# Broadcasting the decay maxima by four transfers of eight heads, or by two of sixteen, in a gated xattn + MoE-LoRA block

## Chip, cores and metric

One core of a Trainium2 chip runs the kernel. The metric is device time in microseconds (us) of one execution, lower is better.

## What is computed

The input is x (32 x 128 x 512) with a context of the same shape. Per batch element, with 16 heads of 32:

```python
ig = (concat(q,k,v) @ Wi + bi);  fg = (concat(q,k,v) @ Wf + bf)      # q = layernorm(x), k = v = context
log_f_cum = concat([0, cumsum(log_sigmoid(fg))])
log_D = tril(log_f_cum[s] - log_f_cum[t]) + ig[t]
D = exp(log_D - max_log_D)                                            # max over t, per row s
C = (q k^T / sqrt(32)) * D
h = (C / max(|C.sum()|, exp(-max_log_D))) @ v;  hn = headwise_norm(h) * ln_scale
x1 = x + tanh(g_xattn) * hn
y  = sum over the top 2 of 8 experts: w_k * FFN_with_LoRA_k(layernorm(x1))   # 512 -> 2048 -> 512, gelu
out = x1 + tanh(g_ffn) * y
```

## The kernel before

The kernel works on 16 pairs of batch elements (256 tokens each). A pipeline over t = -2 .. 16 overlaps three pairs: the FFN of pair t (eight steps i = 0..7, each 256 of the 2048 hidden columns), the end of the FFN of pair t-1, the attention of pair m = t+1 and the normalisation and gates of pair p = t+2. t = -2, -1, 0 and 14, 15, 16 are written out, t = 1 .. 13 is a loop. Each engine has its own hand-written list of instructions, and semaphores join them. The order on each engine is that of its `body(t)`; nothing is planned by a scheduler.

The decay matrix D of the attention needs, for each head, the running maximum M over tokens along the free axis of all 128 partitions. This is how it gets there, in the part that the change touches:

- VectorE, at the end of t-1 (i = 7): it copies the gate sums into `aT` (L788), scans the maximum into `MT` (L792; 32 rows, one for each head of the two elements, of 128 tokens), adds into `FM` (L797), and writes `acol` (L800).
- SyncE, `spread_m`: writes `MT` to the DRAM tensor `mscr` (L281, 16 KB), waits for it, then reads `mscr` back, broadcast over the 128 partitions, into the tile `decay` (L286), in two transfers b = 0, 1 of sixteen heads (8 KB for each partition, 1 MB each). Behind them on the same queue stand `xres` (L314) and `kin` (L261), 512 KB each, then `vin`, which waits for GpSimd.
- ScalarE, i = 0 of t: `em` (L497, an exp that needs only `FM`), then `decays(m, (0, 1))`: sixteen exps (L464), one for each head of the first element, in place in `decay`, with the column of `acol` as bias; then `zs` (L504), a copy of what TensorE transposed for the LoRA branch, then the gelus of the FFN. The exps of units 2 and 3 come later, at i = 2, eight and eight, around a copy.
- A unit j is eight heads of `decay` (`unit(j)`, L170 ff.); GpSimd cuts each unit to its triangle (L335) once the unit's exps are done, and VectorE multiplies it into the scores (L603) from i = 3 on.
- TensorE, i = 0 of t: base products of the first two FFN steps, one piece of the FFN of t-1, the transposes of `zsp` (L967) for which `zs` waits, another piece, and then the LoRA products `hid<-zs,b1w`, which wait for ScalarE's `zs`. Behind them stand transposes of `pe_` (L981), which GpSimd makes (L368) from VectorE's router, and everything of the FFN that follows.

How ScalarE waits before the change:

```python
half = m_bc[js[0] // 2]
act.wait_ge(half.sem, half.at(m, 16))       # once for the sixteen exps of units 0 and 1
```

Of the kernel before, what the change touches and what calls it, by code (L numbers as in the profile page):

```python
# [11 lines left out]
P = 128  # L12
# [16 lines left out]
def past(n):  # L29

    return not isinstance(n, int) or n >= 0
# [8 lines left out]
def flamingo_kernel(nc, x, ctx_tok, ctx_T, gx, gf, wgate, bgate, lnscale, w1t, w2t, b1c, b2, a1r, br, b1lo, a2t, b2lo,  # L40
# [4 lines left out]
    NH = wgate.shape[2] // 2  # L45
# [19 lines left out]
    with ExitStack() as ctx:  # L65
        def sb(name, shape, dt=F32):
            return ctx.enter_context(nc.sbuf_tensor(name, shape, dt))

        def cnt(name, per):
            return Count(ctx.enter_context(nc.semaphore(name)), per)  # L70
# [46 lines left out]
        decay = sb("decay", [P, 2, NH, P])  # L117
# [33 lines left out]
        mscr = nc.dram_tensor("mscr", (HB, P), F32, kind="Internal").ap()  # L151
# [10 lines left out]
        w_hi, w_lo = cnt("w_hi", 0), cnt("w_lo", 0)  # L162

        m_wr, st_o = cnt("m_wr", 16), cnt("st_o", 16)
        m_bc = [cnt(f"m_bc{b}", 16) for b in range(2)]
        passed = cnt("passed", 0)

        c_pool, c_dve, c_act = cnt("c_pool", 0), cnt("c_dve", 0), cnt("c_act", 0)
# [7 lines left out]
        mx_d = cnt("mx_d", 4)  # L176
# [4 lines left out]
        qk_p, c_d, c_hi, c_lo = cnt("qk_p", 8), cnt("c_d", 8), cnt("c_hi", 8), cnt("c_lo", 8)  # L181
# [25 lines left out]
        for c in range(4):  # L207
            n = FC // 4
# [24 lines left out]
        def unit(j):  # L233
            return decay[:, j // 2, 8 * (j % 2):8 * (j % 2) + 8, :]

        def steps(eng, body):

            body(-2)
            body(-1)
            body(0)  # L240
            with eng.Fori(1, NP - 2) as t:
                body(t)
            body(NP - 2)
            body(NP - 1)
            body(NP)

        def ok(n):
            return not isinstance(n, int) or 0 <= n < NP


        @block.sync
        def _(sp):
            def load_x(n):
                if past(n - 1):
                    sp.wait_ge(q_nd.sem, q_nd.at(n - 1, 2))
                sp.dma_start(xin[:, :, :], x_d[n]).then_inc(ld_x.sem, 16)

            def load(n):
                if past(n - 1):
                    sp.wait_ge(cp_k.sem, cp_k.at(n - 1, 2))  # L260
                sp.dma_start(kin[:, :, :], k_d[n]).then_inc(ld_k.sem, 16)  # L261
                if past(n - 1):
                    sp.wait_ge(cp_v.sem, cp_v.at(n - 1, 2))
                sp.dma_start(vin[:, :, :], v_d[n]).then_inc(ld_v.sem, 16)

            def weights(j):
                if j >= SB:
                    sp.wait_ge(w_hi.sem, sum(parts[:j - SB + 1]))
                    sp.wait_ge(w_lo.sem, sum(parts[:j - SB + 1]))
                for src, p0, p1, c0, c1_ in jobs[j][0]:  # L270
                    dst = stage[j % SB][p0:p1, c0:c1_]
                    if len(src.shape) == 3:
                        dst = dst.rearrange("p (a b) -> p a b", b=src.shape[2])
                    sp.dma_start(dst, src).then_inc(ld_w[j % SB].sem, 16)

            def spread_m(n):

                sp.wait_ge(mx_d.sem, mx_d.at(n, 3))
                if past(n - 1):
                    sp.wait_ge(m_bc[1].sem, m_bc[1].at(n - 1, 16))  # L280
                sp.dma_start(mscr, MT[:, :]).then_inc(m_wr.sem, 16)  # L281
                sp.wait_ge(m_wr.sem, m_wr.at(n, 16))
                for b in range(2):
                    if past(n - 1):
                        sp.wait_ge(c_d.sem, c_d.at(n - 1, 4 * b + 4))
                    sp.dma_start(decay[:, b, :, :].rearrange("p h s -> p (h s)"),  # L286
                                 mscr[b * NH:(b + 1) * NH, :].rearrange("h s -> (h s)").partition_broadcast(P))\
                        .then_inc(m_bc[b].sem, 16)

            def body(t):  # L290
                u_, m, p = t - 1, t + 1, t + 2
                if isinstance(t, int) and t == -2:
                    load_x(0)
                    load(0)
                    sp.dma_start(wg, wgate).then_inc(ld_c.sem, 16)
                    sp.dma_start(bg[:, :], bgate.partition_broadcast(P)).then_inc(ld_c.sem, 16)
                    sp.dma_start(tg[:, 0:1], gx.partition_broadcast(P)).then_inc(ld_c.sem, 16)
                    sp.dma_start(tg[:, 1:2], gf.partition_broadcast(P)).then_inc(ld_c.sem, 16)
                    sp.dma_start(lnsg[:, :], lnscale.partition_broadcast(P)).then_inc(ld_c.sem, 16)
                    sp.dma_start(b2g[:, :], b2.partition_broadcast(P)).then_inc(ld_c.sem, 16)  # L300
                    sp.dma_start(brb[:, 0, :], br.partition_broadcast(P)).then_inc(ld_c.sem, 16)
                    sp.dma_start(brb[:, 1, :], br.partition_broadcast(P)).then_inc(ld_c.sem, 16)
                    sp.dma_start(b1s[:, :], b1c).then_inc(ld_c.sem, 16)
                    for j in range(5):
                        weights(j)
                    return
                if ok(p):
                    load_x(p)
                if ok(m):
                    spread_m(m)  # L310

                    if past(m - 1):
                        sp.wait_ge(po_d[1].sem, po_d[1].at(m - 1, 9))
                    sp.dma_start(xres[:, :, :], x_d[m]).then_inc(ld_r.sem, 16)  # L314
                if ok(p):
                    load(p)
                if isinstance(t, int) and t == -1:
                    for j in range(5, len(jobs)):
                        weights(j)
                if ok(u_):  # L320
                    sp.wait_ge(y_d.sem, y_d.at(u_, 2))
                    sp.dma_start(o_d[u_], xoo[:, 2:4, :]).then_inc(st_o.sem, 16)
            steps(sp, body)
            sp.wait_ge(st_o.sem, 16 * NP)
# [87 lines left out]
        def _(act):  # L412
# [41 lines left out]

            def decays(m, js):

                half = m_bc[js[0] // 2]
                act.wait_ge(half.sem, half.at(m, 16))
                if js[0] == 0:
                    act.wait_ge(mx_d.sem, mx_d.at(m, 4))  # L460
                for j in js:
                    for h in range(8):
                        d = unit(j)[:, h, :]
                        last = act.activation(d, d, ACT.Exp, bias=acol[:, 8 * j + h:8 * j + h + 1], scale=-1.0)  # L464
                    last.then_inc(dec_a.sem, 1)
# [16 lines left out]
            def body(t):  # L482
# [4 lines left out]
                for i in range(NS):  # L487
                    if i == 0:
                        if ok(u_):
                            gelu(u_, NS - 1, True)  # L490
                            hi(u_, NS - 1)
                        if ok(m):

                            if past(m - 1):
                                act.wait_ge(em_p.sem, em_p.at(m - 1, 1))
                            act.wait_ge(mx_d.sem, mx_d.at(m, 4))
                            act.activation(em[:, :], FM[:, :], ACT.Exp, scale=-1.0).then_inc(em_a.sem, 1)  # L497
                            decays(m, (0, 1))
                        if ok(t):

                            act.wait_ge(z_p.sem, z_p.at(t, 1))
                            if past(t - 1):
                                act.wait_ge(del_p.sem, del_p.at(t - 1, NS))
                            act.activation(zs[:, :, :].rearrange("p a b -> p (a b)"),  # L504
                                           R[1][:, 0:T].bitcast(F16)[:, 0:2 * T], ACT.Copy).then_inc(z_s.sem, 1)
                            act.preload_act_table_set("gelu_apprx_tanh_and_others")
# [40 lines left out]
                    if i == 2 and ok(m):  # L547
                        decays(m, (2,))
                    if i >= 1 and ok(t):
                        hi(t, i - 1)  # L550
                    if i == 2 and ok(m):
                        decays(m, (3,))
# [574 lines left out]
```

## Time and profile before

| | us |
|---|---|
| median of 3 runs | 1282.55 |
| lowest, highest | 1280.14, 1287.09 |
| the profiled execution's own time | 1283.17 |
| its span, first to last instruction | 1281.3 |
| TensorE busy in it | 1110.1 (87%) |
| VectorE busy | 1019.9 (80%) |
| ScalarE busy | 819.3 (64%) |
| GpSimd busy | 363.5 (28%) |

The profile is of one execution. The span is what the trace shows; the execution's own time is 1.9 us longer. Times in the trace count from the span's start. One turn of the pipeline takes some 75 us (`mscr<-MT` is issued at 613.71 in one turn and at 688.57 in the next). No engine is busy all the time, so busy shares alone don't say what an edit is worth.

### The profile page before, as it was taken

How to read it: one execution, taken by the hardware profiler on the slowest of the kernel's cores; microseconds unless marked ns; L12 is line 12 of the kernel's file. 1: busy time of each engine (PE TensorE's matmuls, PEld its weight loads, DVE VectorE, ACT ScalarE, POOL GpSimd, SP SyncE). 2: the span in 40 equal slices, each digit the busy share in tenths (PEclk: the TensorE clock that was granted, in tenths of full speed). 3: DMA queues.
4: the chain of work that ended last, by engine and by line, in shares of the span. 5: the costliest groups of instructions: out<-in, count | busy, mean ns of one | idle time of the engine just before them, and what ended most of it. 6: DMA issues, size and time to landing. Idle time of an engine off the chain costs nothing.

```text
span 1281.3 us, 33034 instructions
## 1 busy us (share of the span) xinstructions
PE 1110.1 (87%) x12496; PEld 814.2 (64%) x12496; DVE 1019.9 (80%) x1986; ACT 819.3 (64%) x1816; POOL 363.5 (28%) x263
## 2 busy tenths in 40 slices
PE   2149999999898999999899998989899999989997
PEld 1036766666676666667666666766666676666764
DVE  4596978789797878979788897978789797877854
ACT  2647676666757666676766667666665767666442
POOL 3143322312332241233224123322412333230300
PEclk9999999999999999999999999999999999999999
DMA  7812030301203031020303002030300203020000
GB/s 254 271 54 84 19 133 18 116 33 42 89 16 131 16 115 33 36 95 16 131 16 115 33 32 99 16 131 16 115 33 29 103 16 131 0 83 18 1 18 17
DMA packets 38165, 87.41 MB, mean 68 GB/s; under 512 B 5744, under 2 KB 14576, under 8 KB 33392
## 3 DMA queue, kind: packets, MB, share of 16 engines
q1 hardware_dynamic: 38128, 86.91, 19.0%
q8 instruction: 24, 0.39, 0.1%
q14 instruction: 13, 0.11, 0.0%
HBM read 78.25 MB, written 8.65 MB: 68 GB/s over the span
## 4 chain that ended last, share of the span: by engine, by line
ACT 29%; DVE 29%; PE 16%; issue 14%; DMA 9%; POOL 1%; DVEq 1%; SPq 1%; ACTq 0%; POOLq 0%
ACT decay L464 10%; PE hid L858 7%; ACT hid L421 6%; DMA decay<-mscr 5%; PE y L858 5%; ACT gv_h L443 4%; DVE hid L586 4%; DVE hid L584 4%; DVE gv_l L591 2%; ACT C_h L475 2%; DMA mscr<-MT 2%; DVE Ct L603 2%; DVE x L645 2%; DVE uc L641 2%; DVE st L630 2%
## 5 line engine op out<-in xcount | busy, mean ns | idle before, releaser
L858 PE MATMUL hid<-xT_h,w_h 128*128 128x256 f16 x1024 | 280.2, 274 | 18.4 <-ACT hid L421 16.6
L858 PE MATMUL hid<-xT_l,w_h 128*128 128x256 f16 x1024 | 279.8, 273 | 0.0
L858 PE MATMUL hid<-xT_h,w_l 128*128 128x256 f16 x1024 | 279.8, 273 | 0.0
L421 ACT ACTIVATE hid<-hid,b1s 128x256 f32<-128x256 f32 x512 | 207.1, 474 | 69.6 <-PE hid L858 43.8
L858 PE MATMUL y<-w_h,gv_l 128*128 128x512 f16 x512 | 194.6, 380 | 0.0
L858 PE MATMUL y<-w_l,gv_h 128*128 128x512 f16 x512 | 194.0, 379 | 0.0
L858 PE MATMUL y<-w_h,gv_h 128*128 128x512 f16 x512 | 194.0, 379 | 0.0
L858 PE MATMUL u_lora<-a,gv_h 128*128 128x128 f16 x1024 | 163.5, 220 | 35.0 <-DVE gv_l L588 21.6
L441 ACT ACTIVATE gv_h<-hid 128x512 f16<-128x512 f32 x128 | 80.3, 627 | 169.3 <-DVE hid L584 169.2
L464 ACT ACTIVATE decay<-decay,acol 128x128 f32<-128x128 f32 x512 | 154.5, 387 | 34.6 <-DMA decay<-mscr 34.4
L858 PE MATMUL u_lora<-a,gv_l 128*128 128x64 f16 x1024 | 161.1, 193 | 0.0
L607 DVE TENSOR_TENSOR C_l<-Ct,C_h 128x512 f16<-128x512 f32 x128 | 110.3, 903 | 43.1 <-ACT C_h L475 39.6
L858 PE MATMUL hid<-zs,b1w_h 128*128 128x256 f16 x512 | 122.7, 274 | 24.3 <-ACT zs L504 22.4
L401 POOL TENSOR_TENSOR st<-st,mhalf 128x16 f32<-128x16 f32 x32 | 102.6, 3205 | 123.1 <-DVE st L632 123.1
L858 PEld LDWEIGHTS u_lora<-a,gv_l 128*128 128x128 f16 x1024 | 95.8, 98 | 61.8
L335 POOL TENSOR_SCALAR_AFFINE_SELECT decay<-decay 128x1024 f32<-128x1024 f32 x64 | 69.9, 1101 | 225.4 <-ACT decay L464 225.4
L475 ACT ACTIVATE C_h<-Ct 128x512 f16<-128x512 f32 x128 | 76.3, 628 | 83.8 <-DVE Ct L603 83.8
L858 PEld LDWEIGHTS u_lora<-a,gv_h 128*128 128x128 f16 x1024 | 95.0, 98 | 53.6 <-DVE gv_l L588 29.6
L588 DVE TENSOR_TENSOR gv_l<-hid,gv_h 128x512 f16<-128x512 f32 x128 | 96.8, 756 | 38.5 <-ACT gv_h L441 37.8
L858 PEld LDWEIGHTS hid<-xT_h,w_h 128*128 128x128 f16 x1024 | 100.3, 98 | 36.4 <-ACT hid L421 25.8
L858 PE MATMUL hid<-zs,b1w_l 128*128 128x256 f16 x512 | 122.0, 273 | 0.0
L858 PEld LDWEIGHTS hid<-xT_l,w_h 128*128 128x128 f16 x1024 | 100.4, 98 | 14.9
(187 smaller groups left out, 2632.3 us busy)
## 6 DMA issues: line engine op xcount, KB each, us to landing
decay<-mscr SPq DMA_DIRECT2D x32, 1024.0 KB, 5.6
xin<-in_x SPq DMA_DIRECT2D x16, 512.0 KB, 3.5
kin<-in_ctx_T SPq DMA_DIRECT2D x16, 512.0 KB, 8.5
vin<-in_ctx_tok SPq DMA_DIRECT2D x16, 512.0 KB, 3.4
xres<-in_x SPq DMA_DIRECT2D x16, 512.0 KB, 7.5
out<-xoo SPq DMA_DIRECT2D x16, 512.0 KB, 2.8
hid<-in_w1t SPq DMA_DIRECT2D x2, 1024.0 KB, 6.0
xoo<-in_w2t SPq DMA_DIRECT2D x2, 1024.0 KB, 7.1
```

Of the source, the lines that this page charges most:

```text
L335: pool.affine_select(out=d, in_=d, compare_op=ALU.is_ge, fill=0.0, base=0, pattern=[[0, 8], [1, P]], channel_multiplier=-1).then_inc(dec_g ...
L401: pool.tensor_tensor(st[:, 5, hs], st[:, 4, hs], mhalf[:, hs], ALU.pow).then_inc(po_g[b].sem, 1)
L421: act.activation(hid[:, int(second), i % 2, k * T:(k + 1) * T], H[i % 2][:, k * T:(k + 1) * T], ACT.Gelu_apprx_tanh, bias=b1s[:, 2 * i + k ...
L441: act.activation(gv[0][:, i % 2, 1, :], hid[:, 1, i % 2, :], ACT.Copy).then_inc(hi_a.sem, 1)
L443: act.activation(gv[0][:, i % 2, 0, :], hid[:, 0, i % 2, :], ACT.Copy).then_inc(hi_a.sem, 1)
L464: last = act.activation(d, d, ACT.Exp, bias=acol[:, 8 * j + h:8 * j + h + 1], scale=-1.0)
L475: act.activation(Cs[0][:, r % 4], Ct[:, r % 2], ACT.Copy).then_inc(c_hi.sem, 1)
L584: tt(h1.rearrange(pair, k=2), h1.rearrange(pair, k=2), bc2(rb[:, :]), ALU.mult).then_inc(v_d_.sem, 1)
L586: tt(h0, h0, h1, ALU.add).then_inc(g_d_.sem, 1)
L588: tt(gv[1][:, i % 2, 1, :], h1, gv[0][:, i % 2, 1, :], ALU.subtract).then_inc(lo_d.sem, 1)
L607: tt(Cs[1][:, r % 4], Ct[:, r % 2], Cs[0][:, r % 4], ALU.subtract).then_inc(c_lo.sem, 1)
L858: return pe.matmul(out_, l, r, start=start, stop=stop, skip_group_check=True)
```

## The change

M is read back by four transfers of eight heads (4 KB for each partition, 512 KB each), one for each unit, each with a semaphore of its own. Before the eight exps of each unit ScalarE waits for that unit's transfer. The bytes moved, the exps and every other instruction stay. The write to `mscr` now waits for the fourth transfer of the turn before, where it waited for the second.

```diff
-        m_bc = [cnt(f"m_bc{b}", 16) for b in range(2)]
+        m_bc = [cnt(f"m_bc{j}", 16) for j in range(4)]
@@ sync, spread_m
-                    sp.wait_ge(m_bc[1].sem, m_bc[1].at(n - 1, 16))
+                    sp.wait_ge(m_bc[3].sem, m_bc[3].at(n - 1, 16))
                 sp.dma_start(mscr, MT[:, :]).then_inc(m_wr.sem, 16)
                 sp.wait_ge(m_wr.sem, m_wr.at(n, 16))
-                for b in range(2):
+                for j in range(4):
                     if past(n - 1):
-                        sp.wait_ge(c_d.sem, c_d.at(n - 1, 4 * b + 4))
-                    sp.dma_start(decay[:, b, :, :].rearrange("p h s -> p (h s)"),
-                                 mscr[b * NH:(b + 1) * NH, :].rearrange("h s -> (h s)").partition_broadcast(P))\
-                        .then_inc(m_bc[b].sem, 16)
+                        sp.wait_ge(c_d.sem, c_d.at(n - 1, 4 * (j // 2) + 4))
+                    sp.dma_start(unit(j).rearrange("p h s -> p (h s)"),
+                                 mscr[8 * j:8 * j + 8, :].rearrange("h s -> (h s)").partition_broadcast(P))\
+                        .then_inc(m_bc[j].sem, 16)
@@ scalar, decays
-                half = m_bc[js[0] // 2]
-                act.wait_ge(half.sem, half.at(m, 16))
-                if js[0] == 0:
-                    act.wait_ge(mx_d.sem, mx_d.at(m, 4))
                 for j in js:
+                    act.wait_ge(m_bc[j].sem, m_bc[j].at(m, 16))
+                    if j == 0:
+                        act.wait_ge(mx_d.sem, mx_d.at(m, 4))
                     for h in range(8):
```

On SyncE, in the loop, the read-back and what stands behind it read so before (`m_wr`, `c_d`, `po_d1`, `cp_k` are semaphores):

```order
L285 ISA [waits m_wr]
L286 DMA decay<-mscr 128x2048 [waits c_d]
L285 REGISTER_ALU
L286 DMA decay<-mscr 128x2048 [waits c_d]
L313 ISA
L314 DMA xres<-in_x 128x2x512
```

and so now:

```order
L285 ISA [waits m_wr]
L286 DMA decay<-mscr 128x1024 [waits c_d] x2
L285 REGISTER_ALU
L286 DMA decay<-mscr 128x1024 [waits c_d] x2
L313 ISA
L314 DMA xres<-in_x 128x2x512
```

Two more transfers are issued ahead of `xres` and `kin`; their order is the same.

On ScalarE, in the loop, from `em` to `zs`, before:

```order
L497 ACTIVATE em<-FM 32x128 [waits mx_d]
L458 ISA
L464 ACTIVATE decay<-decay,acol 128x128 [waits mx_d,m_bc0]
L464 ACTIVATE decay<-decay,acol 128x128 x15
L501 ISA
L504 ACTIVATE zs<-ring 128x512 [waits del_p,z_p]
```

and now:

```order
L496 ACTIVATE em<-FM 32x128 [waits mx_d]
L458 ISA
L463 ACTIVATE decay<-decay,acol 128x128 [waits mx_d,m_bc0]
L463 ACTIVATE decay<-decay,acol 128x128 x7
L463 ACTIVATE decay<-decay,acol 128x128 [waits m_bc1]
L463 ACTIVATE decay<-decay,acol 128x128 x7
L500 ISA
L503 ACTIVATE zs<-ring 128x512 [waits del_p,z_p]
```

The ninth exp carries a wait that it did not have; no instruction moved.

## Rows read from the trace of the kernel before

**Rows 1.** The chain that ended last, around one turn (start us, us, what)
```profile
613.32 0.29 DVE FM L797
613.71 1.40 DMA mscr<-MT
615.21 4.70 DMA decay<-mscr
...
624.71 0.48 ACT zs L504
```
**Rows 2.** ScalarE in that turn (start us, us, instruction, xcount, idle before, releaser)
```profile
618.20 0.31 ACT L497 ACTIVATE em<-FM 32x128 f32<-32x128 f32 x1
619.93 4.79 ACT L464 ACTIVATE decay<-decay,acol 128x128 f32<-128x128 f32 x16 [1.42 <-DMA decay<-mscr]
```
**Rows 3.** What L464 waited for, 140 to 1130 us (us in all, times)
```profile
  DMA decay<-mscr: 17.9, 13
```
**Rows 4.** SyncE's queue in that turn
```profile
615.21 0.82 SPq L286 DMA_DIRECT2D decay<-mscr  x2
616.29 0.39 SPq L314 DMA_DIRECT2D xres<-in_x  x1
616.78 0.47 SPq L261 DMA_DIRECT2D kin<-in_ctx_T  x1
```
**Rows 5.** Issue to landing, 606 to 632 us: the `decay` tile, then the DMA view
```profile
DMA to landing us min/median/max: 4.7/5.7/6.8
...
xres<-in_x SPq DMA_DIRECT2D x1, 512.0 KB, 7.5
kin<-in_ctx_T SPq DMA_DIRECT2D x1, 512.0 KB, 8.4
```
**Rows 6.** DMA issues, page section 6 (count, KB each, median us to landing)
```profile
xin<-in_x SPq DMA_DIRECT2D x16, 512.0 KB, 3.5
...
mscr<-MT SPq DMA_DIRECT2D x16, 16.0 KB, 1.4
```
**Rows 7.** ScalarE at other turns: four of the loop, then t = 14, -1, 0
```profile
545.08 4.79 ACT L464 ACTIVATE decay<-decay,acol 128x128 f32<-128x128 f32 x16 [1.16 <-DMA decay<-mscr]
...
694.62 4.79 ACT L464 ACTIVATE decay<-decay,acol 128x128 f32<-128x128 f32 x16 [1.26 <-DMA decay<-mscr]
...
994.04 4.79 ACT L464 ACTIVATE decay<-decay,acol 128x128 f32<-128x128 f32 x16 [0.90 <-DMA decay<-mscr]
...
1068.44 4.78 ACT L464 ACTIVATE decay<-decay,acol 128x128 f32<-128x128 f32 x16 [0.97 <-DMA decay<-mscr]
...
1143.85 4.78 ACT L464 ACTIVATE decay<-decay,acol 128x128 f32<-128x128 f32 x16 [1.99 <-DMA decay<-mscr]
...
35.31 4.78 ACT L464 ACTIVATE decay<-decay,acol 128x128 f32<-128x128 f32 x16 [9.87 <-DMA decay<-mscr]
...
97.03 4.79 ACT L464 ACTIVATE decay<-decay,acol 128x128 f32<-128x128 f32 x16 [4.60 <-DMA decay<-mscr]
103.42 0.60 ACT L504 ACTIVATE zs<-ring 128x512 f16<-128x512 f16 x1 [1.60 <-PE ring L967]
```
**Rows 8.** TensorE in the turn of Rows 1
```profile
622.49 0.39 PE L967 MATMUL ring<-identh,zsp 128*128 128x128 f16 x4
...
625.25 0.28 PE L858 MATMUL hid<-zs,b1w_h 128*128 128x256 f16 x1 [1.55 <-ACT zs L504]
...
626.13 0.38 PE L981 MATMUL ring<-ident,pe_ 128*128 128x128 f32 x2
```
**Rows 9.** GpSimd in that turn
```profile
620.80 3.36 POOL L368 TENSOR_TENSOR pe_<-euler,ex 128x18 f32<-128x18 f32 x1 [11.68 <-DVE rt L691]
...
626.13 2.14 POOL L335 TENSOR_SCALAR_AFFINE_SELECT decay<-decay 128x1024 f32<-128x1024 f32 x2
```
**Rows 10.** VectorE in that turn
```profile
628.94 0.42 DVE L716 COPY uv<-u_lora 128x256 f32<-128x256 f32 x1 [2.68 <-PE y L858]
...
640.46 1.25 DVE L588 TENSOR_TENSOR gv_l<-hid,gv_h 128x512 f16<-128x512 f32 x1 [1.73 <-ACT gv_h L441]
```

## The prediction

> **What bounds the kernel now.** I read the chain that ended last first, because no engine is busy all the time. At the start of every turn the chain leaves the compute engines and goes through DRAM: VectorE's FM, the 16 KB write of M (1.40 us), the broadcast back (4.70 us), the sixteen exps, ScalarE's zs [rows 1]. So here the time from the broadcast's issue to its landing is time of the kernel, and an edit on it counts in full until something else is late. Second, ScalarE's own timeline: it ends em at 618.51, has nothing else to do, and waits 1.42 us for the transfer before the first exp at 619.93; the sixteen exps take 4.79 us [rows 2]. Over the thirteen turns of the loop that wait sums to 17.9 us, and nothing but the transfer ends it [rows 3]. This sum is the ceiling for the loop: if unit 0 were there at once, em's end would still hold the exps.
>
> Third, TensorE, which says what is late next. Its LoRA products stand idle for zs for 1.55 us, from 623.70 to 625.25; the transposes that zs also needs are over at 622.88 [rows 8]. zs starts with the end of the exps, so an earlier end of the exps is passed on to TensorE up to about 1.5 us, a little over the 1.42 us that ScalarE can gain.
>
> **How long a transfer of half the size takes.** No row shows the 512 KB broadcast, so I bound it. The two 1 MB broadcasts are issued from 615.21 on, 0.82 us for both [rows 4], so the second goes out some 0.45 us behind the first; they take 4.7 and 6.8 us to land [rows 5]: the first is there at 619.9, the second at about 622.45. The spacing, 2.5 us for 1 MB, is the transfer proper; the rest of the 4.7 us is paid once. xres and kin, 512 KB each and right behind on the queue, land at 616.29 + 7.5 = 623.8 and 616.78 + 8.4 = 625.2 [rows 4, 5]: 1.4 us for 512 KB. Thus transfers of one queue come in one after the other, the fixed part overlapped, and half of the first megabyte should be there 1.25 to 1.4 us sooner, 3.3 to 3.45 us after its issue. The nearest whole row agrees: xin, 512 KB from DRAM to 128 partitions, lands in 3.5 us [rows 6]. From below: if everything above the 1.4 us of the 16 KB write [rows 6] scaled with the bytes, it would be 1.4 + 3.3/2 = 3.05 us; then em's end, 3.30 us after the issue [rows 2, 4], would take over and the whole 1.42 us would go. I take 3.45 us, a gain of 1.25 us, since it rests on the spacing of this very transfer; ends 3.05 and 3.7.
>
> **The parts of the change, for one turn.**
> - Unit 0's exps start 1.25 us sooner, at 618.7. They end after half of 4.79 us, at 621.1.
> - Unit 1's transfer lands when the first megabyte lands now, at 619.9. That is 1.2 us ahead of its exps, so the new wait on the ninth exp ends at once and costs nothing. All sixteen end 1.25 us sooner, at 623.47. That is after the transposes at 622.88, so zs follows the exps as now, and TensorE starts its products 1.25 us sooner, with 0.3 us of idle time left.
> - Units 2 and 3 land at about 622.5, and their exps come at i = 2, over ten us later. Free.
> - Two more issues on SyncE, 0.41 us each, push xres and kin back by 0.8 us at the queue. Ahead of them the same 2 MB moves, so they land where they do now or up to 0.8 us later. xres is read at i = 6, kin by GpSimd only after the scores. Free. If that cover were gone, it would be 0.8 us a turn.
> - The next issue to mscr waits for the fourth broadcast, some 70 us old. Free.
>
> **What stands still while the chain moves up.** GpSimd's pe_ ends at 624.16 whatever the exps do [rows 9]; TensorE asks for it at 626.13 now [rows 8], and at 624.9 then. It holds by 0.7 us. GpSimd's two triangle cuts run to 628.27 [rows 9] and stay there, while VectorE's six small steps on uv start at 627.7 in place of 628.94 [rows 10], so 0.6 us of them comes under the cut. Such an overlap can hurt: at 640.46 L588 took 1.25 us [rows 10]. Here that would delay work for which ScalarE waits on TensorE anyway. I take nothing, and price it as a rival.
>
> **The sum.** In the loop each turn gains the smaller of 1.25 us and its wait. Three turns waited less, 1.16, 0.90 and 0.97 us, the next smallest is 1.26 [rows 7]: 10 x 1.25 + 3.03 = 15.5 us. At t = 14 the wait is 1.99 us [rows 7], the gain 1.25. At t = -1 the exps at 35.31 ended a wait of 9.87 us for the DMA [rows 7], and ScalarE's and VectorE's conversions of the weights hang on them: 1.25. At t = 0 the exps waited 4.60 us, but zs then waits 1.60 us more, for TensorE [rows 7]: nothing. In all 18.0 us.
>
> The profiled execution took 1283.17 us (span 1281.3 and 1.9 around it), so it would take 1265.2. The median of the runs shown is 0.6 us lower, so I forecast **1264.6 us**, 1.4% less. With the ends of the transfer's time: at 3.05 us the waits go entirely, 17.9 + 1.65 + 1.65 = 21 us, 1261.5; at 3.7 us a gain of 1.0 in fifteen turns, some 15 us, 1267.5.
>
> **Rivals.**
> 1. *The small transfers don't overlap.* If each 512 KB took its whole 3.5 us [rows 6] behind the one before, unit 1 would land 7.0 us after the issue, at 622.2; unit 0's exps end at 621.1, so ScalarE stands for 1.1 us at the new wait and ends the sixteen at 624.6, where it does now (624.72). Nothing is gained: 1282 us. The spacing of 1.4 us of xres and kin speaks against it. This is where a rule bears on the case. The Trainium skill (DMA: Bandwidth & Descriptors, "Rules for kernel authors") asks for at least 1 MiB per DMA for the highest bandwidth, which this change gives up. By that rule the halves lose rate, and the end would be that of this rival; by the spacing of the rows they don't, and the sum above stands. I hold with the rows, but keep the case: 5 in 100.
> 2. *The transfers share the 16 engines instead of queueing*, so that all four land together, near where the second lands now, 7.2 us after the issue. Then unit 0 is 2.5 us later than today, fifteen turns lose 2.5 us each, up to 37 us: 1320 us. It decides as soon as unit 0 needs more than 4.7 us. Against it: the two transfers of today are 2.5 us apart though their issues are 0.45 apart [rows 4, 5]. 5 in 100.
> 3. *Part of the gain is given back behind zs*: the triangle cut stretches VectorE's steps, or pe_ or zsp is late in some turns. 0.4 us in thirteen turns costs 5 us: 1270 us. 13 in 100. That all of it is given back, by a wait that I don't see, 4 in 100.
> 4. The forecast: 73 in 100.
>
> **Range and chances.** A measurement of this kernel can tell about 0.5% (6.4 us) from no change. Forecast and rival 3 are faster, 86 in 100; rival 1 and a full give-back are the same, 9; rival 2 is slower, 5. The range takes in both ends of the transfer's time and rival 3, with one us for the spread of the median: 1260.0 to 1272.5.
>
> **What would show it.** Right: unit 0's broadcast takes 3.3 to 3.5 us from issue to landing; ScalarE's wait before the exps sums to about 2 us over the loop in place of 17.9; no idle time before the ninth exp; TensorE's wait for zs falls from 1.55 us to 0.3; a turn takes 1.2 us less. Wrong: a first landing above 4 us, idle time of more than 0.3 us at the ninth exp, or exps that are 1.25 us earlier in a turn that is no shorter.

## The result, and the profile after

| | before | changed |
|---|---|---|
| median | 1283.36 us (4 runs) | 1273.67 us (4 runs, 1273.5 to 1273.88) |
| ratio to before | | 0.9923, 95% interval 0.99 to 0.9947 |
| span of the profiled execution | 1281.3 us | 1271.8 us |

The kernel is faster, by 0.8%, and the whole interval lies under 1: 9.7 us where 18 were forecast. The time lies outside the range (1260.0 to 1272.5), so the size was wrong. The profile tells in which term.

The same turn of the loop in the changed kernel: SyncE's queue, then ScalarE, then TensorE (start us, us, instruction, count, idle before and its releaser).

```profile
610.71 1.77 SPq L286 DMA_DIRECT2D decay<-mscr  x4
612.76 0.50 SPq L314 DMA_DIRECT2D xres<-in_x  x1
613.46 0.39 SPq L261 DMA_DIRECT2D kin<-in_ctx_T  x1
```

```profile
613.69 0.31 ACT L496 ACTIVATE em<-FM 32x128 f32<-32x128 f32 x1
614.60 4.78 ACT L463 ACTIVATE decay<-decay,acol 128x128 f32<-128x128 f32 x16 [0.60 <-DMA decay<-mscr]
619.29 0.57 ACT L503 ACTIVATE zs<-ring 128x512 f16<-128x512 f16 x1
```

```profile
617.98 0.39 PE L966 MATMUL ring<-identh,zsp 128*128 128x128 f16 x4
619.92 0.28 PE L857 MATMUL hid<-zs,b1w_h 128*128 128x256 f16 x1 [0.73 <-ACT zs L503]
...
620.80 0.38 PE L980 MATMUL ring<-ident,pe_ 128*128 128x128 f32 x2
```

The sixteen exps still run without a pause (4.78 us, as in [rows 2]), so the ninth exp's new wait costs nothing; in none of the thirteen turns is there idle time before it. They start 614.60 - 610.71 = 3.89 us after the issue, where they started 4.72 us after it [rows 2, 4]. TensorE's wait for zs fell by the same 0.8 us, from 1.55 [rows 8] to 0.73. What could have been late behind zs was not: GpSimd's `pe_` is there at 619.63, ahead of TensorE's use of it at 620.80, and VectorE's first small step on uv takes the 0.42 us that it took before [rows 10].

```profile
616.28 3.35 POOL L368 TENSOR_TENSOR pe_<-euler,ex 128x18 f32<-128x18 f32 x1 [11.66 <-DVE rt L690]
623.61 0.42 DVE L715 COPY uv<-u_lora 128x256 f32<-128x256 f32 x1 [1.87 <-PE y L857]
```

Over the thirteen turns of the loop, what ScalarE waited for before the exps:

```profile
  DMA decay<-mscr: 10.0, 13
```

It was 17.9 us [rows 3], so 7.9 us are gone. From the first write of M in the loop to the one at t = 14 the kernel before took 1136.99 - 164.50 = 972.49 us, the changed one 1127.74 - 163.03 = 964.71: 7.8 us less. What was taken off the wait arrived whole in the length of the turns.

The waits of the loop's turns [rows 7] now lie between 0.60 and 1.16 us. This is the longest, then t = 14 and t = -1:

```profile
243.22 4.78 ACT L463 ACTIVATE decay<-decay,acol 128x128 f32<-128x128 f32 x16 [1.16 <-DMA decay<-mscr]
...
1134.34 4.78 ACT L463 ACTIVATE decay<-decay,acol 128x128 f32<-128x128 f32 x16 [1.72 <-DMA decay<-mscr]
...
36.05 4.78 ACT L463 ACTIVATE decay<-decay,acol 128x128 f32<-128x128 f32 x16 [10.13 <-DMA decay<-mscr]
```

**One number carries the rest of this text**: the time from the issue of unit 0's broadcast to the first exp, as the mean over the thirteen turns of the loop, worked out for each kernel from the rows of the issue and of the first exp. Before: 4.68 us (4.20 to 5.02). Changed: 4.07 us (3.89 to 4.46). Forecast: 3.45. em's end holds the exps until about 3.3 us, so nothing below that can be seen in it.

### The profile page after: what moved, and what is told of

It reads as the page before. It is cut to its first block, busy times and chain, and to the rows that moved or that the text cites. A ratio compares the mean times of both kernels' runs of the same rounds, so it can differ in the third digit from the quotient of the medians.

```text
span 1271.8 us, 33066 instructions
## 1 busy us (share of the span) xinstructions
PE 1109.5 (87%) x12496; PEld 813.8 (64%) x12496; DVE 1020.1 (80%) x1986; ACT 819.9 (64%) x1816; POOL 363.9 (29%) x263
## 4 chain that ended last, share of the span: by engine, by line
ACT 29%; DVE 29%; PE 16%; issue 15%; DMA 8%; POOL 1%; SPq 1%; DVEq 1%; ACTq 0%; POOLq 0%
ACT decay L463 10%; PE hid L857 7%; ACT hid L421 6%; DMA decay<-mscr 5%; PE y L857 5%; ACT gv_h L443 4%; DVE hid L585 4%; DVE hid L583 4%; DVE gv_l L590 2%; ACT C_h L474 2%; DMA mscr<-MT 2%; DVE Ct L602 2%; DVE x L644 2%; DVE uc L640 2%; DVE st L629 2%
```

## The experiments

Each experiment ran on one chip with the kernel before beside it; ratios are to that. Eighteen kernels ran, e1 to e18. e1, e4, e5, e6, e9, e13, e14 and e16 ran once, so their times are rough, and the text rests on their traces; the others ran four times or more. They fall in three groups: who slows the first transfer, what other sizes do, and where the pieces lie in DRAM.

### Is it the transfer itself, its followers, or its source?

**e1_alone**: unit 0's broadcast has the queue for itself.

```diff
                         .then_inc(m_bc[j].sem, 16)
+                    if j == 0:
+                        sp.wait_ge(m_bc[0].sem, m_bc[0].at(n, 16))
```

> The changed kernel, but SyncE waits for unit 0's transfer to land before it issues the other three. In the changed kernel unit 0's exps start 3.9 to 4.5 us after the issue where I forecast 3.45. Theory A (the transfers issued behind unit 0's slow it while it runs): alone, it lands as forecast, 3.2 to 3.6 us after the issue, and its exps start at 3.4 to 3.6. Theory B (a 512 KB broadcast costs 3.9 us or more by itself, since its fixed part is larger than the spacing suggests): it stays at 3.9 to 4.1 us. Either way unit 1's exps now wait for a transfer issued some 4 us late, so the kernel is slower than the changed one: a turn grows by 1 to 1.5 us, some 1285 to 1300 us in all.

Measured: 3.76 us, 1304.12 us in all (one run). In the turn whose broadcast is issued at 623.98, the first eight exps and the next eight:

```profile
627.77 2.45 ACT L465 ACTIVATE decay<-decay,acol 128x128 f32<-128x128 f32 x8 [0.49 <-DMA decay<-mscr]
631.77 2.45 ACT L465 ACTIVATE decay<-decay,acol 128x128 f32<-128x128 f32 x8 [1.55 <-DMA decay<-mscr]
```

Between the theories: the followers cost unit 0 some 0.3 us (3.76 against 4.07), half of what is to be explained. The time in all was worse than I had said, as the second wait came to 1.5 to 2.0 us in every turn.

**e4_rows**: the same four transfers, reading a weight tensor's rows.

```diff
-                                 mscr[8 * j:8 * j + 8, :].rearrange("h s -> (h s)").partition_broadcast(P))\
+                                 w1t.rearrange("(p a) f -> p (a f)", p=P)[:, 1024 * j:1024 * j + 1024])\
-  ... ACT.Exp, bias=acol[:, 8 * j + h:8 * j + h + 1], scale=-1.0)
+  ... ACT.Exp, bias=mhalf[:, h:h + 1], scale=-1.0)
```

> The changed kernel with the four transfers reading 4 KB rows of a weight tensor, other bytes for each partition, in place of the same 4 KB for all 128 (the exps then work on these numbers with a constant bias, so the decay matrix and the output are left wrong; sizes, order and waits are the same). Theory C (128 reads of the same 4 KB crowd one spot of DRAM and that is why the first is slow): the first lands at 3.3 to 3.6 us. If the source doesn't matter (A or B): 3.9 to 4.1 us as in the changed kernel, time within 3 us of it.

Measured: 3.55 us, 1266.65 us in all (one run; 1285.88 before on that chip).

```profile
609.79 4.78 ACT L463 ACTIVATE decay<-decay,mhalf 128x128 f32<-128x128 f32 x16 [0.25 <-DMA decay<-in_w1t]
```

This is the landing and the gain (19 us) that I had forecast. So the working from the spacing was sound for a plain 512 KB load, and something in the broadcast from mscr was not.

**e5_before_rows**: the same exchange of source in the kernel before (two transfers of 8 KB rows, bias likewise).

> The kernel before, its two 1 MB transfers reading 8 KB rows of a weight tensor, other bytes for each partition, in place of the same 8 KB for all (the exps then work on these numbers with a constant bias, so the decay matrix and the output are left wrong). If 128 reads of one place cost something at 1 MB too (theory C in general form), the first lands 0.3 to 0.6 us sooner than in the kernel before, exps at 4.1 to 4.4 us after the issue, and the time falls by 4 to 8 us. If the harm belongs to the 4 KB transfers alone, it stays at 4.5 to 4.8 us and the time within 2 us of before.

Measured: 4.83 us, 1282.81 us in all (1282.94 before). No gain, a little worse than 4.68. At 1 MB, in pieces of 8 KB, the broadcast is no slower than a plain load; of the two sizes compared, it costs something in the one of 4 KB only.

**e6_one_row**: as e4_rows, but each transfer broadcasts one 4 KB row, `w1t[j:j + 1, 0:1024]`.

> As e4_rows, but every one of the four transfers broadcasts one 4 KB row of the weight tensor to the 128 partitions (again other data under the exps, a constant bias, and a wrong output). It tells whether e4_rows is fast because its partitions read different bytes or because it doesn't read mscr, which was written 1.4 us earlier. Theory C (same address): exps at 3.9 to 4.1 us after the issue, as in the changed kernel. Rival D (the fresh write to mscr slows the reads behind it): 3.5 to 3.6 us, as in e4_rows.

Measured: 3.71 us; ten of the thirteen turns at 3.54 to 3.72, three at 4.04 to 4.11. Reading one address for all 128 partitions is thus not the cause, my theory C fell, and D (the fresh write) was next.

**e9_old_row**: as the changed kernel, but the broadcasts read `mold`, a tensor like mscr, written once at the start.

```diff
+                    sp.dma_start(mold, ident[0:HB, :]).then_inc(ld_old.sem, 16)     # at t = -2
-                                 mscr[8 * j:8 * j + 8, :]....partition_broadcast(P))\
+                                 mold[8 * j:8 * j + 8, :]....partition_broadcast(P))\
```

> As the changed kernel, but the four transfers broadcast from a second internal DRAM tensor of mscr's size, written once at the start (from the identity's first 32 rows) and never again; mscr is still written and waited for in every turn. The exps work on these numbers with a constant bias, so decay and output are left wrong; the start is some 5 us longer for the extra write. Rival D (the fresh write slows the reads of mscr): exps at 3.5 to 3.7 us after the issue, as when one old row of a weight tensor was broadcast (3.71 in the mean). If the place or kind of the tensor matters and not the write: 3.9 to 4.1 us, as in the changed kernel.

Measured: 4.08 us, just as the changed kernel. The write has nothing to do with it; D fell too.

### Other sizes

`CUTS` lists the heads of each transfer, and the exp of a transfer's first head carries its wait:

```diff
-                for j in range(4):
+                for k, (h0, h1) in enumerate(CUTS):
...
+                    sp.dma_start(decay[:, :, :, :].rearrange("p b h s -> p (b h s)")[:, h0 * P:h1 * P],
+                                 mscr[h0:h1, :].rearrange("h s -> (h s)").partition_broadcast(P))\
+                        .then_inc(m_bc[k].sem, 16)
```

**e2_8_8_16** (`[(0, 8), (8, 16), (16, 32)]`):

> Three transfers in place of four: eight, eight and sixteen heads. Theory A (followers slow the first): the number of followers falls by one, so if the harm comes from how many are issued, the first lands 0.1 to 0.3 us sooner than in the changed kernel and the time falls to 1269 to 1272 us. If it comes from the packets of 4 KB, or from the first transfer alone (theory B), the landing of the first stays at 3.9 to 4.1 us in most turns and the time at 1273 to 1275 us.

**e3_4_4_8_16**, and once more as **e12_4_4_8_16_again**:

> Four transfers of four, four, eight and sixteen heads: the first is 256 KB. If landing time is a fixed part plus bytes at the rate of the spacing (0.6 us for 256 KB), the first lands 0.6 us sooner than the 512 KB one, at 3.3 to 3.5 us after its issue, which is where em ends on ScalarE, and the loop loses nearly all its wait: 0.6 us a turn less, but the second piece may then hold the fifth exp for 0.1 to 0.6 us. Time 1265 to 1272 us. If the first stretch of any burst is slow whatever its size (theory B), the first lands at 3.6 to 3.9 us and the time is 1270 to 1275 us.

> Four, four, eight and sixteen heads once more, on the same chip as the two others: ratio 0.986 to 0.989, exps 3.2 to 3.4 us after the issue.

**e7_changed_again**, the changed kernel on the chip of e5, e6 and e8:

> The changed kernel once more, to have it on the same chip as the others: a ratio of 0.991 to 0.994 to the kernel before, exps 4.0 to 4.1 us after the issue in the mean over the loop.

**e8_4_12_16** (`[(0, 4), (4, 16), (16, 32)]`):

> Three transfers of four, twelve and sixteen heads: 256 KB first, then the rest of the first element. The first lands before em ends, as in the kernel with four, four, eight and sixteen (3.3 us). The twelve heads land with the first megabyte, at 4.6 to 5.0 us; four exps from 3.3 on end at 4.6, so the fifth waits 0 to 0.4 us in each turn. If so the time is that of the four pieces within 3 us, ratio 0.986 to 0.990. If fewer but larger transfers escape the slow stretch (packets of 6 KB), it is up to 2 us better; if the second piece is slowed like the 512 KB one was, the fifth exp waits 0.5 us or more and the ratio is 0.990 to 0.993.

**e10_4444_16** (four of four heads, one of sixteen) and **e11_eight_of_4**:

> Five transfers: four of four heads, one of sixteen. Theory E (what stands behind a transfer on the queue, and the size of its packets, moves the slowest of the 16 engines, and with it the landing): 4 + 4 + 8 + 16 had its first landing at 3.3 us and then some waits at the ninth exp. With the third piece halved the ninth exp should wait 0.1 us or less in most turns, ratio 0.984 to 0.988. Against it: a fifth issue of 0.42 us; if the number of issues is what counts, waits at the fifth or ninth exp grow to 0.3 us or more and the ratio is 0.989 to 0.993.

> Eight transfers of four heads, 2 KB for each partition. The first element's pieces land as with four of four and one of sixteen, since only what is far behind differs: same ratio within 0.002. SyncE issues for 3.4 us, xres and kin go out some 2 us later than in the changed kernel, and nobody waits for them. If packets of 2 KB lower the rate of the whole queue, or xres becomes late, the kernel is slower than with five transfers by 2 us or more.

| kernel | heads of each transfer | issue to first exp | waits for `decay` in the loop | ratio (95% interval) |
|---|---|---|---|---|
| before | 16, 16 | 4.68 us | 17.9 us | 1 |
| changed | 8, 8, 8, 8 | 4.07 | 10.0 | 0.9923 (0.99 to 0.9947) |
| e7, the same again | 8, 8, 8, 8 | 3.98 | 8.8 | 0.9932 (0.9915 to 0.9948) |
| e2 | 8, 8, 16 | 4.16 | 11.3 | 0.9935 (0.9918 to 0.9951) |
| e3 | 4, 4, 8, 16 | 3.32 | 2.8 | 0.9874 (0.9858 to 0.9891) |
| e12, the same again | 4, 4, 8, 16 | 3.28 | 2.0 | 0.9867 (0.9844 to 0.989) |
| e8 | 4, 12, 16 | 3.83 | 19.6 | 1.0038 (1.0025 to 1.0052) |
| e10 | 4, 4, 4, 4, 16 | 3.33 | 4.8 | 0.9912 (0.9889 to 0.9935) |
| e11 | 4 x 8 | 3.31 | 1.4 | **0.9847** (0.9821 to 0.9872) |

(The waits are what ended ScalarE's idle time before its exps between 140 and 1125 us.) e3 and e12 answered to what was expected of them, and e7 nearly (3.98 us, where 4.0 to 4.1 was expected). e2, e8, e10 and e11 did not: e11 was to have the ratio of e10 within 0.002 and is 0.0065 lower. e8 begins with the same 256 KB as e3, and its first landing is 0.5 us later. What stands behind it differs: one transfer of twelve heads in place of four and eight. This is the turn whose broadcast is issued at 620.46:

```profile
624.26 1.28 ACT L466 ACTIVATE decay<-decay,acol 128x128 f32<-128x128 f32 x4 [0.51 <-DMA decay<-mscr]
626.27 3.62 ACT L466 ACTIVATE decay<-decay,acol 128x128 f32<-128x128 f32 x12 [0.73 <-DMA decay<-mscr]
```

In e10, where sixteen heads stand behind the four small pieces, the fourth piece is late in three of the thirteen turns, such as this one, 0.90 us of idle time before the thirteenth exp. In e11, where four heads stand behind them, it is late in none (the second block):

```profile
538.50 3.61 ACT L466 ACTIVATE decay<-decay,acol 128x128 f32<-128x128 f32 x12
543.01 1.28 ACT L466 ACTIVATE decay<-decay,acol 128x128 f32<-128x128 f32 x4 [0.90 <-DMA decay<-mscr]
```

```profile
610.39 4.77 ACT L466 ACTIVATE decay<-decay,acol 128x128 f32<-128x128 f32 x16
```

e10 begins with the same 256 KB as e12 and has more small pieces behind it, and on the same chip it is 5 us slower. Its waits are 2.8 us longer over the loop; the rest of the 5 us is not explained.

The trace also records the packets of the 16 DMA engines. I took the completion write of each of the 16 engines for unit 0's transfer, from the first packet of the burst on, in the mean of the thirteen turns. In single turns that I followed, the first exp came 1.32 to 1.37 us after the *last* of the sixteen:

| kernel | first engine done | last engine done | apart |
|---|---|---|---|
| before (1 MB) | 2.88 us | 3.34 us | 0.46 us |
| changed | 1.99 | 2.71 | 0.72 |
| e1_alone | 1.35 | 2.28 | 0.93 |
| e4_rows | 1.67 | 2.18 | 0.51 |
| e3 (256 KB, 256 KB behind it) | 0.95 | 1.89 | 0.94 |
| e8 (256 KB, 768 KB behind it) | 1.10 | 2.48 | 1.38 |

A transfer has landed when its slowest engine is done. The Trainium skill (DMA: Bandwidth & Descriptors, "Why a DMA increments its semaphore by 16 and not by 1") says that a transfer runs on up to 16 engines that finish independently and that only the full 16 means that all data has landed; these records agree, with 0.5 to 1.4 us between the first and the last. Half the bytes took 0.9 us off the first engine and 0.6 off the last. A transfer's neighbours on the queue change how far the last one trails: that is shown by e3 against e8, one kernel, in which the size and the row length of what follows change together. Why, isn't.

### Where the pieces lie in DRAM

e6 read one row in each transfer and was fast, e9 did the same from another tensor and was slow. The difference that I followed: e6's rows lie 8 KB apart, e9's, like mscr's, follow each other every 4 KB.

**e13_old_spaced**: e9 with `mold` twice as long and the pieces 8 KB apart (`mold[16 * j:16 * j + 8, :]`).

> As e9_old_row (a second internal DRAM tensor, written once, read by all four transfers, constant bias, decay and output left wrong), but the four rows of 4 KB lie 8 KB apart, as the rows of the weight tensor did in e6_one_row. Rival F (neighbouring 4 KB pieces of one place slow each other: units 0 and 1 are read side by side by engines that have drifted apart): exps at 3.6 to 3.8 us after the issue. Rival G (where or what the tensor is decides, not the spacing): 4.0 to 4.1 us, as in e9_old_row.

**e14_one_row_adjacent**: e6 with the pieces adjacent (`w1t[j // 2, 1024 * (j % 2):1024 * (j % 2) + 1024]`).

> As e6_one_row (one 4 KB row of a weight tensor broadcast by each transfer, constant bias, decay and output left wrong), but the four pieces follow each other without a gap, as in mscr. Rival F: 4.0 to 4.1 us. Rival G: 3.7 us, as in e6_one_row.

Measured: e13 3.52 us (e9: 4.08), e14 4.09 us (e6: 3.71). The waits in the loop, e13, then e14:

```profile
  DMA decay<-mold: 3.1, 12
```

```profile
  DMA decay<-in_w1t: 10.3, 13
```

The place makes the difference, in either tensor, in both directions. Then whole kernels.

**e15_apart**: unit 0's piece 8 KB ahead of the others, M written by two transfers.

```diff
-                sp.dma_start(mscr, MT[:, :]).then_inc(m_wr.sem, 16)
+                sp.dma_start(mscr[0:8, :], MT[0:8, :]).then_inc(m_wr.sem, 16)
+                sp.dma_start(mscr[16:40, :], MT[8:32, :]).then_inc(m_w2.sem, 16)
```

> A whole kernel again: the changed one, with unit 0's 4 KB of M 8 KB away in DRAM from the next piece. M is written by two transfers (8 heads, then 24), SyncE waits for the first before unit 0's broadcast and for the second before unit 1's. Units 1, 2 and 3 stay adjacent. If the adjacency of unit 0's piece to unit 1's, read just behind it, is what costs (rival F), its exps start 3.5 to 3.7 us after the issue, the loop's waits fall from 10 to about 4 us, and the ratio is 0.985 to 0.989. If it is the adjacency of the later pieces, or if the second write gets in the way, 3.9 to 4.1 us and 0.991 to 0.995.

**e16_old_first_apart**: the same places, read from the old tensor, with one write.

> As e13_old_spaced (old tensor, constant bias, decay and output left wrong), but only unit 0's piece stands apart; units 1, 2 and 3 are adjacent, as in e15_apart, and M is written by one transfer. If unit 0's own distance to its neighbour is enough, exps at 3.5 to 3.7 us, and e15_apart failed for its second write. If the later pieces matter too, 3.9 to 4.1 us.

**e17_two_copies**: M written whole to two places 16 KB apart, units 0 and 2 read from the one, 1 and 3 from the other. **e18_multiples_of_8k**: the same with 20 KB.

```diff
+                sp.dma_start(mscr[0:HB, :], MT[:, :]).then_inc(m_wr.sem, 16)
+                sp.dma_start(mscr[HB:2 * HB, :], MT[:, :]).then_inc(m_w2.sem, 16)        # e18: HB + 8
```

> A whole kernel: M is written twice, whole, to two places 16 KB apart; units 0 and 2 are read from the first copy, 1 and 3 from the second, so that no two of the four pieces are closer than 8 KB. SyncE waits for the first write before unit 0 and for the second before unit 1. If spacing is what counts and the second write costs little, exps at 3.5 to 3.7 us, the loop's waits fall to 3 to 5 us, ratio 0.985 to 0.989. If the second write spoils it, as I suspect of e15_apart, 3.9 us or more and 0.991 to 0.994.

> As e17_two_copies, a whole kernel, with the second copy of M 20 KB behind the first in place of 16 KB, so that all four pieces begin at a multiple of 8 KB from the tensor's start (0, 24, 8 and 32 KB), as they did in e6_one_row and e13_old_spaced, and not in e17_two_copies (0, 20, 8, 28). If where the pieces begin is what counts, exps at 3.5 to 3.7 us, the loop's waits 3 to 5 us, ratio 0.985 to 0.989. If the second write is what spoils it, as in e17_two_copies: 3.9 to 4.1 us, 0.991 to 0.994.

| kernel | where the four pieces begin, KB | issue to first exp | ratio (95% interval) |
|---|---|---|---|
| changed | 0, 4, 8, 12 | 4.07 us | 0.9923 (0.99 to 0.9947) |
| e9 (old tensor) | 0, 4, 8, 12 | 4.08 | |
| e14 (weights) | 0, 4, 8, 12 | 4.09 | |
| e15 | 0, 8, 12, 16 | 4.07 | 0.9918 (0.9901 to 0.9934) |
| e16 (old tensor) | 0, 8, 12, 16 | 4.10 | |
| e17 | 0, 20, 8, 28 | 4.00 | 0.9915 (0.9894 to 0.9936) |
| e6 (weights) | 0, 8, 16, 24 | 3.71 | |
| e13 (old tensor) | 0, 8, 16, 24 | 3.52 | |
| e18 | 0, 24, 8, 32 | 3.59 | 0.9904 (0.9885 to 0.9923) |

e15 gained nothing, and e16 says that its second write was not to blame. e17 has every piece at least 8 KB from the next and is slow, so the distance (rival F) is not what counts; e18 differs from it by 4 KB in where units 1 and 3 begin, and is fast:

```profile
610.74 4.78 ACT L467 ACTIVATE decay<-decay,acol 128x128 f32<-128x128 f32 x16
```

In this turn the exps start 0.1 us after em's end, less idle time than the view marks. So in these nine kernels the exps start 3.52 to 3.71 us after the issue, near the forecast of 3.45, where all pieces begin at multiples of 8 KB of their tensor, and 4.00 to 4.10 us where one or more of them doesn't, whether the tensor is fresh or old, internal or an input. These are means: e6 has three turns over 4.0 us and e18 one, and e16 has nine turns at 3.74 to 3.94 and four at 4.50 to 4.81.

Unit 0's own piece begins at 0 in all nine. What differs is where the pieces behind it begin, so the difference comes by the followers, as in e1, and the two findings need not be two costs. (Why e18, at 3.59, is a little under the 3.76 of e1 is open.) The 16 engines say the same. Counted from the issue, and not from the first packet as in the table above, the first of them was done with unit 0's transfer after 2.7 to 2.8 us in e6, e13, e15, e16 and e18, where unit 1 begins at a multiple of 8 KB, as in e1, where nothing follows (2.80). It was done at 3.25 to 3.31 us in the changed kernel, e9, e14 and e17, where unit 1 begins at an odd multiple of 4 KB. e4_rows reads plain rows at the offsets 0, 4, 8 and 12 KB and is fast (3.55), so it takes a broadcast.

The early first landing is paid for by the later ones. From the issue of unit 0's transfer to each landing, in the mean over the loop:

| kernel | first | second | third | fourth |
|---|---|---|---|---|
| before | 4.66 us | 7.28 us | | |
| changed | 4.05 | 5.45 | 6.82 us | 8.30 us |
| e14 | 4.07 | 5.42 | 6.88 | 8.38 |
| e13 | 3.50 | 5.57 | 7.70 | 10.09 |
| e6 | 3.69 | 5.70 | 7.73 | 10.29 |
| e18 | 3.56 | 5.60 | 7.59 | 10.04 |
| e4_rows | 3.53 | 4.90 | 6.46 | 7.75 |

The four transfers in one turn of the changed kernel (at 610.71), then in one of e18 (at 607.32), each from its own issue:

```profile
DMA to landing us min/median/max: 3.9/5.3/6.7
```

```profile
DMA to landing us min/median/max: 3.4/5.6/8.7
```

With all pieces at multiples of 8 KB, 2 MB take 10.0 to 10.3 us in place of 8.3 to 8.4. This kernel can afford it, as the exps of units 2 and 3 come much later. Why the place does this is open.

e18 wins back 0.5 us a turn at the first exp. A turn takes 73.81 us against 74.22 in the changed kernel, in one trace of each. In the whole time the gain is not clear of noise: its ratio lies 0.2% under that of the changed kernel, the intervals overlap, and it missed the 0.985 to 0.989 that was expected of it.

## Why the prediction came out as it did

- **The bound** was read rightly: at each turn's start ScalarE waits for the broadcast, and 7.9 us less of that wait made the loop 7.8 us shorter. Nothing was given back behind zs, so rival 3 did not come in.
- **The new wait** cost nothing, as forecast; rival 1 needed 1.1 us there, the sixteen exps run through. Rival 2 (all land together) would have made the first later than 4.7 us; it was sooner. The transfers did lose some rate: 1.5 MB took 4.25 us from the first landing to the fourth, 1.4 us for 512 KB, where 1 MB took 2.62 us from the first landing to the second, and all 2 MB were there after 8.30 us in place of 7.28. The Trainium skill (DMA: Bandwidth & Descriptors, "Rules for kernel authors") asks for at least 1 MiB per DMA for the highest bandwidth, and these landings agree with it. That rule would have spoken against every step here all the same: the fastest kernel has eight transfers of 256 KB, and on this path the first landing counts, not the rate.
- **The step that failed is the price of the half transfer**: "half of the first megabyte should be there 1.25 to 1.4 us sooner, 3.3 to 3.45 us after its issue". It was 0.61 us sooner, 4.07 us, outside both ends that I gave, 3.05 and 3.7. Times 13 this is 7.9 us where 15.5 stood in the sum. One of the prediction's own signs of being wrong, a first landing above 4 us, came. The rows that I leaned on (xin [rows 6], the spacing of xres and kin [rows 5]) were plain loads, and for those it holds: e4_rows has 3.55. I took it that what stands behind a transfer on the queue leaves it alone, "transfers of one queue come in one after the other". For a broadcast in 4 KB pieces that is not so: with nothing behind it, it has 3.76 (e1), with followers at multiples of 8 KB 3.52 to 3.71 (e6, e13, e18), and with followers every 4 KB, as in the changed kernel, 4.07. Why the followers' place matters is open.
- **Unit 1's landing** missed too: forecast when the first megabyte lands now, 4.7 us after the issue, it was 5.45 us in the mean. It cost nothing, since unit 0's exps run until about 6.5 us.
- **t = 14** gained 0.3 us (from a wait of 1.99 us to 1.72) in place of 1.25, by the same error.
- **The start** seems to have gained 1.5 us (first write of the loop at 163.03 in place of 164.50), near the 1.25 forecast, but neither the gain nor its cause is shown. In e7, the same kernel again, that write came at 164.95. And at t = -1 the exps of the changed kernel started later after the issue than before (4.47 us against 4.22). One weight transfer on that chain, `hid<-in_w2t`, landed in 6.7 us in place of 8.1, 7.5 in e7. The term came out near its size by luck.
- The range was too narrow because neither of its ends was drawn from a broadcast of this size: 3.05 halves what the 1 MB broadcast takes above a 16 KB write, and 3.7 lies just above the plain loads. The change itself did what it says: 64 broadcasts of 512 KB in place of 32 of 1024.

## What to carry to other kernels

When work waits for a transfer at its head, cut the transfer so that the first piece is small, and keep what stands right behind it small too: eight transfers of four heads gave 1.5%, and 4, 12 and 16 heads lost 0.4%. Try several cuts, since 4, 4, 4, 4 and 16 (0.9912) did worse than 4, 4, 8 and 16 (0.9867) and I can explain only a part of it. Price a smaller transfer by a row of the same kind (source pattern, row length, neighbours on the queue), not by half the spacing of large ones, and if there is none, keep the old time as one end of the range.

## What the runs showed of the hardware

- The landing of a broadcast from 4 KB pieces depends on where the pieces of the transfers behind it begin: 3.52 to 3.71 us from issue to use when all begin at multiples of 8 KB of the tensor, 4.00 to 4.10 us when not, in nine kernels. The later transfers go the other way: the fourth lands after 10.0 to 10.3 us at multiples of 8 KB (e6, e13, e18), after 8.3 to 8.4 when the pieces follow each other (changed, e14). Broadcasts of 8 KB pieces (before, 4.68) were no slower than plain rows of 8 KB (4.83). The mechanism is open.
- The 16 engines end one transfer 0.5 to 1.4 us apart. A larger transfer behind a small one went with a later landing of the small one: 3.83 us with 768 KB behind 256 KB (e8), 3.32 and 3.28 with 256 KB behind it (e3, e12).
